# Four picked tiles in place of five in each turn of layer 0: the third chunk is gathered whole

### Which function is being tuned?

```python
h = jnp.maximum(_layernorm(x, axis=-1), 0.0)
# layer 0
m = jnp.concatenate([h[src], edge_attr_16], axis=1)
m = jnp.maximum(m @ w1a + b1a, 0.0) @ w1b + b1b
agg = segment_sum(m, dst) / jnp.maximum(segment_sum(1, dst), 1.0)[:, None]
h2 = jnp.concatenate([h, agg], axis=1)
x = x + jnp.maximum(h2 @ w2a + b2a, 0.0) @ w2b + b2b
# layer 1
h = jnp.maximum(_layernorm(x, axis=-1), 0.0)
m = jnp.maximum(h[src] + edge_attr_32, 0.0)
x = x + (1.0 + eps[0]) * h + segment_sum(m, dst)
```

### What does the change do?

The pick of slot 2 is dropped from layer 0's table, so that the slot's fifth tile is gathered. The edge product still writes five tiles at once, so the rows of the edge operand that held the picked features are set to zero for that slot, and the first layer's ReLU takes all five tiles of it from the gathered buffer. The gate in the middle of a chunk's gathers counts the picks of the slots before it. A wait stands ahead of `lay_out`.

```diff
--- before.py
+++ after.py
@@ -36,7 +36,8 @@
               Pick(3, 3, 5, 6), Pick(4, 4, 6, 4))
 PICK_ROWS = len(PICK_TABLE)
 
-LAYER_PICKS = ((tuple(pick for pick in PICK_TABLE if pick.tile == TILES - 1),) * 2,
+WHOLE_SLOT = 2
+LAYER_PICKS = ((tuple(pick for pick in PICK_TABLE if pick.tile == TILES - 1 and pick.slot != WHOLE_SLOT),) * 2,
                (PICK_TABLE, PICK_TABLE))
 
 BATCH_SLOTS = ((0, 1), (2, 3), (4,))
@@ -678,6 +679,7 @@
                     nc.vector.memset(ln_eps[:, :], LN_EPS).then_inc(ln_eps_ready, 1)
                     nc.vector.memset(zero_col[:, :], 0.0)
                     nc.vector.memset(edges[64:PICK_ROW, :, 0:P], 1.0)
+                    nc.vector.memset(edges[PICK_ROW:P, WHOLE_SLOT:2 * SLOTS:SLOTS, 0:P], 0.0)
                     dve.wait_ge(counted, 2)
                     nc.vector.tensor_copy(window_f[:, :], window_i[:, :])
                     nc.vector.tensor_scalar(minus_piece[:, :], piece_i[:, :], -1.0, None, ALU.mult)
@@ -815,7 +817,7 @@
                 LOOK, SELECT = 3, 3
                 edge_home = [k % 3 for k in range(SLOTS)]
                 pick_home = [5 + n % 2 for n in range(ROUND)]
-                wide_home = [0, 1, 2, 0, 1] * 2
+                wide_home = [n % WIDES for n in range(ROUND)]
             else:
                 LOOK, SELECT = 2, 1
                 pick_home = [0, 1, 2, 5, 6, 7, 0, 1, 2, 5, 6, 7, 2, 5]
@@ -858,6 +860,11 @@
                 if layer == 0:
                     return sum(pick.slot < k - 1 for pick in picks[odd(turn)]) - (k == 0)
                 return sum(pick.slot < k for pick in picks[odd(turn)])
+
+            def halves_ahead(k, turn):
+                if layer == 0:
+                    return sum(pick.slot < k for pick in picks[odd(turn)])
+                return picks_ahead(k, turn) + 1
 
             def at(turn, k):
 
@@ -938,7 +945,7 @@
                         pool.sem_inc(opened, 1)
                         for t in range(tiles_in(k, odd(turn))):
                             if t == tiles_in(k, odd(turn)) // 2 and not first:
-                                pool.wait_ge(halves_summed, picks_before(turn) + (picks_ahead(k, turn) + 1))
+                                pool.wait_ge(halves_summed, picks_before(turn) + halves_ahead(k, turn))
                                 pool.sem_inc(opened, 1)
                             pool.indirect_dma_start(
                                 gathered_rows(k, row)[:, t, :], None, table,
@@ -980,7 +987,8 @@
                     def edge_products(k, turn):
                         i = number(turn)
                         pe.wait_ge(edge_in, 16 * i + 16)
-                        pe.wait_ge(picks_copied, picks_before(turn) + (picks_of(k, turn)[0] + ROUND + 1))
+                        for n in picks_of(k, turn):
+                            pe.wait_ge(picks_copied, picks_before(turn) + (n + ROUND + 1))
                         pe.wait_ge(rectified, SLOTS * i + (k + SLOTS + 1 - since(edge_home, k)))
                         nc.tensor.matmul(bank[edge_home[k]][:, 0:TILES * H1], edge_t(k, odd(turn)),
                                          w_edge[:, :, :].rearrange("p t n -> p (t n)"),
@@ -1089,8 +1097,9 @@
                             act.wait_ge(added, SLOTS * i + (k + SLOTS + 1))
                             tiles = tiles_in(k, odd(turn))
                             act.wait_ge(multiplied, SLOTS * i + (k + SLOTS + 1))
-                            nc.scalar.activation(message[k][:, TILES - 1, 0:row],
-                                                 bank[edge_home[k]][:, (TILES - 1) * H1:TILES * H1], ACT.Relu)
+                            if tiles < TILES:
+                                nc.scalar.activation(message[k][:, TILES - 1, 0:row],
+                                                     bank[edge_home[k]][:, (TILES - 1) * H1:TILES * H1], ACT.Relu)
                             nc.scalar.activation(message[k][:, 0:tiles, 0:row], gathered_rows(k, row)[:, 0:tiles, :],
                                                  ACT.Relu).then_inc(rectified, 1)
 
@@ -1279,6 +1288,8 @@
                     def chunks(turn, first=False, last=False):
                         if not last:
                             next_indices(step_on(turn, 1))
+                            if layer == 0 and not first:
+                                dve.wait_ge(hot, SLOTS * number(turn))
                             lay_out(step_on(turn, 1))
                         for k in range(SLOTS):
                             earlier, slot = at(turn, k - 2)
```

### What does the profiler show before the change?

The page is one execution under the profiler, slowest core; times in us unless marked ns, Lnnn a source line. Parts: engine busy times, 40 slices in busy tenths (PEclk is TensorE's granted clock), DMA queues, the critical chain, the costliest instruction groups (busy, mean ns, idle before and its releaser), DMA issues. The chain is left out here.

```text
span 7441.6 us, 129766 instructions
## 1 busy us (share of the span) xinstructions
PE 6482.2 (87%) x32834; PEld 5373.8 (72%) x32835; DVE 3805.8 (51%) x9052; ACT 4356.9 (59%) x8692; POOL 4530.4 (61%) x4799
## 2 busy tenths in 40 slices
PE   7888888888888888888888888898888888888888
PEld 5766766666666666666677777777777777777777
DVE  5444444444434444444446666666666666666665
ACT  5555555555555555555555666666666666666664
POOL 5666666666666666666654666666666666666665
PEclk8999999999999999999998999999999999999999
DMA  3222222222222222222211111111111111111111
GB/s 103 55 54 54 54 54 54 57 53 54 55 54 54 54 54 54 54 56 55 54 44 40 44 43 44 41 41 43 43 43 41 41 44 43 41 41 43 44 39 39
DMA packets 331465, 367.46 MB, mean 49 GB/s; under 512 B 87161, under 2 KB 256536, under 8 KB 331166
## 3 DMA queue, kind: packets, MB, share of 16 engines
q0 software_dynamic: 152000, 160.05, 12.0%
q1 hardware_dynamic: 46276, 130.67, 5.4%
q10 hardware_dynamic: 133146, 76.25, 3.6%
HBM read 358.17 MB, written 8.46 MB: 49 GB/s over the span
## 5 line engine op out<-in xcount | busy, mean ns | idle before, releaser
L964 PE MATMUL bank<-part_high,owner_hot 125*128 125x448 f32 (+1 forms) x10500 | 4199.8, 400 | 439.1 <-issue 348.4
L964 PE MATMUL bank<-part_low,owner_hot 125*128 125x448 f32 (+1 forms) x10500 | 4088.4, 389 | 291.6 <-issue 287.3
L943 POOL DMA_INDIRECT gathered<-projected_rows,indices x2500 | 2366.9, 947 | 1454.2 <-issue 649.7
L943 POOL DMA_INDIRECT gathered<-hidden_rows,indices x2250 | 2138.8, 951 | 1308.3 <-issue 623.1
L964 PEld LDWEIGHTS bank<-part_high,owner_hot 125*128 125x128 f32 x10500 | 2101.0, 200 | 743.1 <-issue 438.1
L964 PEld LDWEIGHTS bank<-part_low,owner_hot 125*128 125x128 f32 x10500 | 2101.3, 200 | 623.0 <-issue 416.3
L1203 DVE SCALAR_TENSOR_TENSOR hidden<-window_f,places_now,bank 128x512 f32<-128x512 f32 x1500 | 1105.6, 737 | 1443.7 <-remote 1051.2
L1065 ACT ACTIVATE owner_hot<-owner_in,minus_piece 125x256 fp32r<-125x256 f32 (+2 forms) x3948 | 1591.3, 484 | 90.6 <-remote 38.5
L1070 ACT ACTIVATE owner_hot<-owner_hot 125x1792 fp32r<-125x1792 f32 (+1 forms) x750 | 1275.6, 1701 | 23.8
L1086 ACT ACTIVATE message_parts<-messages 128x320 fp32r<-128x320 f32 x625 | 293.2, 469 | 1128.0 <-issue 622.3
L1077 ACT COPY edges<-bank 32x128 f32<-32x128 f32 x625 | 161.2, 258 | 1324.4 <-remote 1185.8
(11 more groups left out here) (125 smaller groups left out, 2692.1 us busy)
## 6 DMA issues: line engine op xcount, KB each, us to landing
owner_in<-owner_rows SPq DMA_DIRECT2D x188, 448.0 KB
edges<-in_edge ACTq DMA_DIRECT2D x124, 400.0 KB
gathered<-projected_rows,indices POOLq DMA_INDIRECT x2500
gathered<-hidden_rows,indices POOLq DMA_INDIRECT x2250
hidden<-owner_rows SPq DMA_DIRECT2D x62, 448.0 KB
edges<-in_edge ACTq DMA_DIRECT2D x124, 200.0 KB
projected_rows<-projected SPq DMA_DIRECT2D x25, 168.0 KB
sources<-in_src_cols SPq DMA_DIRECT2D x1, 1562.5 KB, 6.8
```

The source lines that it names most:

```text
L943: pool.indirect_dma_start(gathered_rows(k, row)[:, t, :], None, table, bass.IndirectOffsetOnAxis(ap=index(k, odd(turn))[:, t:t + 1], axis= ...
L964: last = nc.tensor.matmul(bank[pick_home[home]][:, 0:PITCH * D].rearrange("p (f b) -> p f b", b=PITCH)[:, :, 0:rows.shape[2]], pick_hot(pi ...
```

### How long did it take before?

| what | value |
|---|---|
| time, median of 3 | 7441.33 us (7436.98 to 7443.45) |
| time of the profiled execution | 7443.33 us |
| its span | 7441.6 us |
| PE (TensorE matmul) busy | 6482.2 us, 87% |
| PEld (weight load) busy | 5373.8 us, 72% |
| DVE (VectorE) busy | 3805.8 us, 51% |
| ACT (ScalarE) busy | 4356.9 us, 59% |
| POOL (GpSimd) busy | 4530.4 us, 61% |
| granted TensorE clock, mean | 0.931 of full speed |
| software DMA queue of the gathers | 12.0% of 16 engines' span |

### What did the forecast say?

TensorE was taken to bound layer 0, with GpSimd close behind: 125 turns x 3.0 us saved is 375 us, giving 7066 us; about 45 us given back for GpSimd made 7110 us, range 7030 to 7480 us.

### What happened to the run time?

The kernel now needs 2.8% more time.

The kernel became slower: 7649.17 us (median of 8 runs, 7636.57 to 7672.76) against 7440.37 us of the kernel before (8 runs, 7435.56 to 7452.01). The ratio is 1.0284, with a 95% interval of 1.0269 to 1.0299. That is 209 us more, or 1.67 us for each of the 125 turns of layer 0.

The account below looks back on a forecast made before the run.

Parts of the forecast that it names:

- The step that failed first: Layer 0: TensorE, busy nearly all the stretch and idle mostly under "issue", sets the turn's length of 30.5 us.
- The second: TensorE's layer 0 turn: with stalls unchanged, dropping one pick's fourteen products saves 3.0 us, to 27.5 us; 375 us over 125 turns.
- The third: GpSimd in layer 0: idle gaps, 2.52 us between 2011.20 and 2014.66, are waits at TensorE's gates and shrink with the turn.
- 1.25 us, the spacing inside a run of gathers: GpSimd in layer 0: a gather costs 0.944 us plus a 0.3 gap, so 21 gathers need 26.2 us a turn.
- the other way: Layer 0: gaps belong to the gathers, 1.524 us each, 21 take 32.0 us; 7631 us; chance of slower by over 0.2% 0.32.
- hardly a row shows an engine waiting for a gather: Sign against the other way: layer 0's rows show VectorE and TensorE hardly ever waiting for a gather.

### Why was the prediction wrong?

The prediction was 7110 us, with a range of 7030 to 7480 us and a chance of 0.62 for faster. The measured 7649.17 us is 209 us slower than before and outside the range.

**The main cause: the extra gather.** The change gives GpSimd one gather more in each of the 125 turns of layer 0. With the one gather more added to the kernel before, and with five picks kept, the kernel took 7615.87 us against 7436.43, a ratio of 1.0239 (1.0222 to 1.0256). With that gather left out of the kernel after, it took 7486.86 us, 162 us less. In layer 0, with its gates in place, the gathers set the pace, at about 1.53 us each: 20 gathers make a turn of 30.5 us, 21 one of 32.1 us, 18 one of 27.8 us. The 162 to 179 us that the gather costs are most of the 209.

**The step that failed first: TensorE sets the length of the turn.** It was read from a busy share near nine tenths (433.20 us of 500) and from idle time labelled "issue"; the rows cited for both show one group of products alone, with 233.1 us. Leaving out 20 of TensorE's 70 pick products a turn in the kernel before gave 7423.52 us, 13 us less in place of 512. Leaving out 60 of the 70 gave 0.5% less (one run of each). The label "issue" says that the profile shows no releaser, and not that the engine is held up by its own work. With two gathers fewer a turn and all of TensorE's work kept, the kernel took 7116.66 us, and the turn shrank by 2.7 us.

**The second: with the stalls as they are, one pick less takes 3.0 us off the turn, 375 us in all.** With the pick gone and the extra gather left out, the kernel took 7486.86 us, 50 us more than before and not 375 less. The stalls did not stay; they took up what the pick gave back. TensorE's idle time between 2000 and 2500 us grew from 66.8 to 114.4 us (500 less its busy 433.20 before and 385.60 after).

**The third: GpSimd's pauses are waits at gates that TensorE opens, and shrink as the turn does.** Some do end at TensorE's sums (30.6 us of the 190.5 us of idle time before, between 2000 and 2500 us), but they did not shrink. Their sum went with the gathers: 190.5 us for 328 gathers before, 192.3 for 327 after, 193.5 for 325 with the sums cut to a seventh. Without the gates in layer 0 the pauses grew, and the kernel took 8058.88 us, a ratio of 1.0634 (1.0594 to 1.0673). So 1.25 us, the spacing inside a run of gathers, was the wrong price; with the pauses it is 1.51 to 1.54 in every kernel that kept its gates (1300 to 1321 gathers between 1000 and 3000 us). One gather more or less cost a little less than that, 1.43 us added and 1.28 us for each of two left out. An estimate comes near: 1.25 us in the run and about 0.2 us more of pause behind it, as the pause grew from 2.35 us behind runs of 8 to 3.48 us behind runs of 13.

**What was right.** The prediction named the other way with its mechanism: the gaps belong to the gathers, since both layers issue the same 328 in 500 us while TensorE's work differs. It gave 7631 us, 18 us below the result. That it came so near is in part luck: it priced the gather alone, and that kernel measured 7615.87 us; the rest of the result is a cost that no step had. This way was discounted because hardly a row shows an engine waiting for a gather. That does not clear the gathers: VectorE's and ScalarE's long waits (12.10 and 7.31 us at the end of a run of 13 gathers in the kernel after) stand under "remote", that is, without a releaser that the profile knows on this core.

**The rest of the change costs a little too.** With four picks and 20 gathers the kernel is 50 us slower than with five picks and 20 gathers (ratio 1.0062, 1.0045 to 1.0079). That kernel holds the changed gates, the new waits and the larger ReLU together with the missing pick, and they were not taken apart. The low clock, 0.83 between 2000 and 2500 us, is unlikely to be the reason, since the kernel before with only ten of the fourteen products in each pick ran layer 0 at 0.82 to 0.84 and took 7423.52 us. What the traces do show is that GpSimd's gathers come in more short runs: between 1000 and 3000 us, 27 runs before were 2 gathers long and 16 were 4, against 92 and 59 in this kernel and 84 and 51 in the kernel after. With its pause a gather in a run of 2 takes about 1.7 us in the kernel after, in a run of 4 about 1.6 us, and in a run of 13 about 1.5 us, as in a run of 8 before. Why the runs break up was not tested.

**What stays open.** Why the pauses come with the gathers was not settled. In the stretches read, while GpSimd goes through a run of gathers, TensorE's products come to be more than a microsecond apart, and VectorE and ScalarE wait for signals of work that TensorE shows as long done; they go on some 2 to 3 us after the run ends. That looks as if issuing gathers holds the other engines up, with GpSimd itself then stopping at its next wait, but no run isolated it. The bytes are not the limit: in 500 us the same 328 gathers of the kernel before moved 16.11 MB in layer 0 and 5.39 MB in layer 1. A shared port could play a part: the Trainium skill, "SBUF — State Buffer", section "SBUF: two separate sides", says that VectorE in some modes locks GpSimd out of a shared port while it writes descriptors, so that a DMA appears blocked. This trace does not show it: 650 gathers between 2000 and 3000 us of the kernel after took 938 to 957 ns each, so none was stretched. Whether such a lock stands in the pauses, no row tells.

### What carries over to other kernels?

Before moving work between two engines, count the units of each engine's work per turn in two stretches with different mixes: the one whose rate is the same in both (here 328 gathers in 500 us, in layers with 5 and 7 picks) is the first suspect, even if its engine shows nearly 40% idle time. Price a unit by the stretch divided by the count, pauses included (1.52 us), and not by the spacing inside a run (1.25 us); here one unit added or left out cost 1.28 to 1.43 us. Busy shares and idle time without a releaser don't say who sets the pace; adding or leaving out a few units of each side, one side at a time, does.

### What did the hardware show that was not expected?

- TensorE, busy for 87% of the time, could lose two sevenths of its pick products in layer 0, and the kernel took only 0.2% less: the turn stayed at 30 us.
- GpSimd paused the longer, the longer its run of gathers had been: 1.64 us behind runs of 4, 2.35 us behind runs of 8, 3.48 us behind runs of 13.
- Waits that hold GpSimd back made the kernel faster: without them in layer 0 the ratio was 1.0634, and GpSimd's idle time rose from about 190 to 227.7 us in 500.
- The granted clock in layer 0 fell as TensorE had less to do in the same time, and the kernels with shortened picks were not slower by it: 0.97 with 18 gathers a turn, 0.94 before, 0.84 with ten products a pick, 0.62 with two. In the kernel after the same products come 0.20 us apart in one place (2040.63 and 2040.83) and 0.37 us apart in another:

```profile
...
2021.53 0.57 PE L971 MATMUL bank<-part_high,owner_hot 125*128 125x448 f32 x1
...
2021.90 0.57 PE L971 MATMUL bank<-part_low,owner_hot 125*128 125x448 f32 x1
...
```

  The Trainium skill, "TensorE: Matmul & The Clock Gate", section "Part 1: The HAM clock gate", says that the array runs at 1.2 GHz when it has been idle and at 2.4 GHz when busy. The trace agrees: 0.37 us and 0.20 us are nearly in those two levels' ratio. In the kernels with shortened picks the low clock was a mark of slack and not a cost; for the kernel after, no run separates it.
- The same kernel before took 7436 us on one chip and 7567 us on another, 1.8% apart, so each ratio is taken against the kernel before on the same chip.
